# A fused state-space and mixture-of-experts layer: the token's base travels in the routing table

## What was changed

A table row grows from 136 to 264 numbers: `x1`, the normalized token, the token number and the logit. The buffers `x1` and `n2` become parts of `rows`. The shared blocks are taken in the order 6 to 15, 0 to 5. For the first ten of these VectorE adds the shared output to `x1` in the row, and only then GpSimd scatters the block's rows; the rows of blocks 0 to 5 are scattered at once, with `x1` alone. VectorE adds the routed result to the first part of the loaded row, which is scattered to the output. Thirteen shared blocks now run ahead of the routed tiles and three behind them. For blocks 0 to 5 ScalarE writes the scaled shared output over `x1`, and six accumulating DMAs add it to the output. The scaling by the score moves from VectorE to ScalarE, the result from ScalarE to VectorE. The tile map and the splitting of the routed weights come later in VectorE's loop.

```diff
-ROW = 136
+ROW = 264
-EARLY = 12
+LATE = 6
+MIDDLE = 3
+    EARLY = BLOCKS - LATE
+    FIRST = EARLY + MIDDLE
...
-        x1 = sb("x1", [P, NT, D])
         rows = sb("rows", [P, NT, ROW])
+        x1 = rows[:, :, 0:D]
+        n2 = rows[:, :, D:2 * D]
...
+        def block_of(b):
+            return (b + LATE) % BLOCKS
...
             for k in range(4):
-                sp.wait_ge(s_scattered[k], 16 * NT // 4)
+                sp.wait_ge(s_first_rows[k], 16 * LATE * BT // 4)
+                sp.wait_ge(s_scattered[k], 16 * EARLY * BT // 4)
             for j in range(TILES):
                 load_tile(j)
...
+            def late_base(b):
+                n = block_of(b)
+                act.wait_ge(s_o, b + 1)
+                if b == EARLY:
+                    for k in range(4):
+                        act.wait_ge(s_first_rows[k], 16 * LATE * BT // 4)
+                run(x1[:, n * BT:(n + 1) * BT, :], down_bank[b % 2][:].rearrange("p (t d) -> p t d", t=BT), ACT.Copy,
+                    scale=o_scale[:, 0:1]).then_inc(s_late, 1)
...
+            def tile_scale(j):
+                k = j % XRING
+                act.wait_ge(s_score, j // 2 + 1)
+                for s in range(SH):
+                    last = run(x_in[k][:, s, D:2 * D], x_in[k][:, s, D:2 * D], ACT.Copy, scale=score[:, k, s:s + 1])
+                last.then_inc(s_scaled, 1)
...
-            def routed_result(j):
-                k = j % XRING
-                act.wait_ge(r_o, j + 1)
-                after(act, s_stored[k], 16 * SH * (j // XRING))
-                run(result[k], down_bank[j % 2][:, 0:SLOTS], ACT.Copy, scale=o_scale[:, 0:1]).then_inc(r_out, 1)
...
-                if b == 3:
+                if b == 5:
                     tile_map()
-                if b in (4, 6, 8):
-                    routed_weights_lo(b // 2 - 2)
+                if b in (7, 8, 9):
+                    routed_weights_lo(b - 7)
...
+            def routed_result(j):
+                own = x_in[j % XRING][:, :, 0:D]
+                dve.wait_ge(r_o, j + 1)
+                v.scalar_tensor_tensor(out=own, in0=down_bank[j % 2][:, 0:SLOTS].rearrange("p (s d) -> p s d", s=SH),
+                                       scalar=o_scale[:, 0:1], in1=own, op0=ALU.mult, op1=ALU.add).then_inc(r_out, 1)
...
-            for i in range(NT):
-                scatter_row(i)
+            for i in range(LATE * BT):
+                scatter_row(i, s_first_rows[i % 4])
+            for b in range(EARLY):
+                pool.wait_ge(s_base, b + 1)
+                for t in range(BT):
+                    scatter_row(block_of(b) * BT + t, s_scattered[t])
...
-                                         result[k][:, P * s:P * (s + 1)], None).then_inc(s_stored[k], 16)
-
-            def add_base(b):
-                pool.wait_ge(s_base, b + 1)
-                g.dma_start(out_tiles[:, b * BT:(b + 1) * BT, :], x1[:, b * BT:(b + 1) * BT, :],
+                                         x_in[k][:, s, 0:D], None).then_inc(s_stored[k], 16)
+
+            def add_late(b):
+                n = block_of(b)
+                pool.wait_ge(s_late, b - EARLY + 1)
+                g.dma_start(out_tiles[:, n * BT:(n + 1) * BT, :], x1[:, n * BT:(n + 1) * BT, :],
                             accum_op=ALU.add).then_inc(s_out, 16)
...
-            for b in range(BLOCKS):
-                add_base(b)
-            pool.wait_ge(s_out, 16 * BLOCKS)
+            for b in range(EARLY, BLOCKS):
+                add_late(b)
+            pool.wait_ge(s_out, 16 * LATE)
```

More of the change, by code:

```diff
@@ L81, in sem @@
             return ctx.enter_context(nc.semaphore(name))
-        x1 = sb("x1", [P, NT, D])
         rows = sb("rows", [P, NT, ROW])
+        x1 = rows[:, :, 0:D]
+        n2 = rows[:, :, D:2 * D]
+        row_id = rows[:, :, 2 * D]
+        row_top = rows[:, :, 2 * D + 1]
         n2T_hi = sb("n2T_hi", [P, T], F16)
@@ L149, in block_kernel @@
         x_in = [x_ring[:, k] for k in range(XRING)]
-        result = [w_line[:, XRING * SH * ROW + SLOTS * k:XRING * SH * ROW + SLOTS * (k + 1)] for k in range(XRING)]
         xT_hi = [sb(f"xT_hi{k}", [P, SLOTS], F16) for k in range(XTRING)]
@@ L205, in block_kernel @@
         s_scattered = [sem(f"rows_scattered{k}") for k in range(4)]
+        s_first_rows = [sem(f"late_rows_scattered{k}") for k in range(4)]
         s_count, s_map = sem("expert_counts_ready"), sem("tile_map_steps")
@@ L208, in block_kernel @@
         s_hh, s_hl, s_o, s_base = sem("sh_hidden_hi"), sem("sh_hidden_lo"), sem("sh_down"), sem("sh_base")
+        s_late = sem("sh_late_ready")
         s_out = sem("output_stored")
@@ L262, in _ @@
             for k in range(4):
-                sp.wait_ge(s_scattered[k], 16 * NT // 4)
+                sp.wait_ge(s_first_rows[k], 16 * LATE * BT // 4)
+                sp.wait_ge(s_scattered[k], 16 * EARLY * BT // 4)
             for j in range(TILES):
                 load_tile(j)
-            sp.wait_ge(s_out, 16 * BLOCKS)
+            sp.wait_ge(s_out, 16 * LATE)
         @block.tensor
@@ L308, in transpose_n2 @@
                     i = q * PT + BT * b + t
-                    last = nc.tensor.transpose(bank[5 + b][:, P * t:P * (t + 1)], rows[:, i, 0:D], identity)
+                    last = nc.tensor.transpose(bank[5 + b][:, P * t:P * (t + 1)], n2[:, i, :], identity)
                 last.then_inc(s_t2, 1)
@@ L349, in shared_gate_up @@
             def shared_gate_up(b):
-                tok = slice(b * SEQ, (b + 1) * SEQ)
+                tok = slice(block_of(b) * SEQ, (block_of(b) + 1) * SEQ)
                 for c in range(FC):
@@ L362, in shared_down @@
                 pe.wait_ge(s_hl, b * FC + FC)
-                after(pe, s_base, b - 1)
+                after(pe, s_base, min(b - 1, EARLY))
+                after(pe, s_late, b - 1 - EARLY)
                 for t in range(BT):
@@ L378, in transpose_tile @@
                 for s in range(SH):
-                    last = nc.tensor.transpose(tile_bank[j % 2][:, P * s:P * (s + 1)], x_in[j % XRING][:, s, 0:D], identity)
+                    last = nc.tensor.transpose(tile_bank[j % 2][:, P * s:P * (s + 1)], x_in[j % XRING][:, s, D:2 * D], identity)
                 last.then_inc(s_xt, 1)
@@ L445, in _ @@
             pe.wait_ge(s_x1, PAIRS * 2)
-            for b in range(EARLY):
+            for b in range(FIRST):
                 shared_gate_up(b)
@@ L462, in _ @@
             load_expert(0)
-            shared_down(EARLY - 1)
+            shared_down(FIRST - 1)
             transpose_tile(0)
             transpose_tile(1)
-            pe.wait_ge(s_silu, EARLY * FC)
-            pe.wait_ge(s_hid, EARLY * FC)
+            pe.wait_ge(s_silu, FIRST * FC)
+            pe.wait_ge(s_hid, FIRST * FC)
             for j in range(TILES):
@@ L472, in _ @@
                 if j == 0:
-                    pe.wait_ge(s_base, EARLY)
+                    pe.wait_ge(s_late, MIDDLE)
                 if j >= 2:
@@ L477, in _ @@
                     load_expert(j + 1)
-            for b in range(EARLY, BLOCKS):
-                if b == EARLY:
+            for b in range(FIRST, BLOCKS):
+                if b == FIRST:
                     pe.wait_ge(r_silu, TILES)
@@ L484, in _ @@
                 shared_gate_up(b)
-                if b == EARLY:
+                if b == FIRST:
                     routed_down(TILES - 1)
                     pe.wait_ge(r_out, TILES)
-                if b > EARLY:
+                if b > FIRST:
                     shared_down(b - 1)
@@ L523, in norm2 @@
                     i = q * PT + t
-                    last = run(rows[:, i, 0:D], x1[:, i, :], ACT.Identity, bias=nb2[q % 2][:, t:t + 1],
+                    last = run(n2[:, i, :], x1[:, i, :], ACT.Identity, bias=nb2[q % 2][:, t:t + 1],
                                scale=r2[q % 2][:, t:t + 1])
@@ L581, in tile_score @@
                     act.wait_ge(s_xin[i % XRING], 16 * (i // XRING + 1))
-                run(tanh[:, of, :], x_ring[:, of, :, D + 1], ACT.Tanh, scale=l_scale[:, 0:1]).then_inc(s_tanh, 1)
+                run(tanh[:, of, :], x_ring[:, of, :, 2 * D + 1], ACT.Tanh, scale=l_scale[:, 0:1]).then_inc(s_tanh, 1)
                 act.wait_ge(s_tanh, j // 2 + 1)
-                after(act, s_scaled, j + len(tiles) - XRING)
                 run(score[:, of, :], tanh[:, of, :], ACT.Identity, bias=half[:, 0:1], scale=0.5).then_inc(s_score, 1)
+            def tile_scale(j):
[4 more added lines that the diff above has]
+                last.then_inc(s_scaled, 1)
             def tile_hi(j):
@@ L600, in routed_hi @@
                 run(hid_hi[j % HRING][:], hid[j % 2][:], ACT.Copy).then_inc(r_hh, 1)
-            def routed_result(j):
-                k = j % XRING
-                act.wait_ge(r_o, j + 1)
-                after(act, s_stored[k], 16 * SH * (j // XRING))
-                run(result[k], down_bank[j % 2][:, 0:SLOTS], ACT.Copy, scale=o_scale[:, 0:1]).then_inc(r_out, 1)
-            for b in range(EARLY + 1):
```

(75 more changed lines are left out.)

## What the kernel has to compute

```python
n1 = layernorm(x)
h_t = a * h_{t-1} + B @ n1_t                # scan over the sequence, a = diagonal(A)
x1 = x + C @ h + D * n1
n2 = layernorm(x1)
shared = swiglu(n2, shared_gate, shared_up, shared_down)
logits = n2 @ gate_w.T
e = argmax(logits); score = sigmoid(max(logits))
routed = swiglu(score * n2, r_gate[e], r_up[e], r_down[e])   # one expert for each token
out = x1 + shared + routed
```

## The kernel as it stood

| | |
|---|---|
| time, median of 3 runs | 323.78 us (322.55 to 324.17) |
| profiled execution, time and span | 324.12 us, span 322.3 us |
| busy: PE, DVE, ACT, POOL | 233.6, 241.7, 202.9, 168.7 us |
| 230 to 270 us, routed stage: PE, DVE, ACT, POOL busy | 38.11, 32.87, 32.85, 30.85 us of 40 |
| 190 to 270 us: ACT result copy (L606), 32 times | 15.0 us busy, mean 470 ns |
| last routed VectorE instruction (L933) ends | 274.1 us |
| last shared base (L883) ends | 293.1 us |

### Profiler output for the unedited kernel

How to read it: one execution, slowest core, us unless ns; L and a number is a source line. 1 busy time by engine, 2 the same in 40 slices (tenths; PEclk the granted TensorE clock), 3 DMA queues, 4 the chain that set the end, 5 groups by cost and what they waited for, 6 DMA issues and landing times. The chain is left out here.

```text
span 322.3 us, 7124 instructions
## 1 busy us (share of the span) xinstructions
PE 233.6 (72%) x2210; PEld 171.1 (53%) x2210; DVE 241.7 (75%) x698; ACT 202.9 (63%) x446; POOL 168.7 (52%) x165
## 2 busy tenths in 40 slices
PE   0754939659796398698895999978999899981000
PEld 0433626346465164455564998867888787551000
DVE  4799986798976779999986899767888796681000
ACT  2554798898875664355563898677878797660000
POOL 1000000037767777778100277777777777769941
PEclk9999897998979699979998999999999999999555
DMA  7997000001111111331051022433333321119994
GB/s 237 395 291 222 3 1 2 0 16 57 52 54 52 53 54 63 121 121 45 28 150 52 10 85 78 119 93 116 99 106 108 104 67 48 53 44 116 178 180 46
DMA packets 28276, 30.00 MB, mean 93 GB/s; under 512 B 3920, under 2 KB 25296, under 8 KB 27696
## 3 DMA queue, kind: packets, MB, share of 16 engines
q0 software_dynamic: 12992, 13.77, 19.5%
q1 hardware_dynamic: 15248, 15.77, 16.5%
HBM read 15.76 MB, written 15.99 MB: 99 GB/s over the span
## 5 line engine op out<-in xcount | busy, mean ns | idle before, releaser
L985 POOL DMA_INDIRECT out<-w_full x78 | 81.3, 1043 | 51.8 <-ACT w_full L606 29.5
L969 POOL DMA_INDIRECT table<-rows,place x64 | 65.2, 1018 | 81.2 <-DVE place L745 62.3
L402 PE MATMUL bank<-xT_hi,w_split 128*128 128x256 f16 x156 | 43.2, 277 | 0.0
L403 PE MATMUL bank<-xT_lo,w_split 128*128 128x256 f16 x156 | 43.1, 276 | 0.0
L404 PE MATMUL bank<-xT_hi,w_split 128*128 128x256 f16 x156 | 43.1, 276 | 0.0
L416 PE MATMUL bank<-w_split,hid_hi 128*128 x156 | 29.7, 220 | 5.4 <-DVE hid_lo L933 5.0
L570 ACT ACTIVATE n1T<-bank,g_scale 128x512 f32<-128x512 f32 x32 | 21.8, 687 | 16.7 <-PE bank L358 16.7
L524 ACT ACTIVATE rows<-x,nb,r 128x128 f32<-128x128 f32 x64 | 25.5, 480 | 9.8 <-DVE nb L702 9.8
L926 DVE SCALAR_TENSOR_TENSOR hid<-bank,h_scale,n1T 128x512 f32<-128x512 f32 x39 | 29.3, 750 | 1.7 <-PE bank L404 1.7
L870 DVE SCALAR_TENSOR_TENSOR hid<-bank,h_scale,n1T 128x512 f32<-128x512 f32 x32 | 23.3, 747 | 8.5 <-ACT n1T L570 6.3
L933 DVE TENSOR_TENSOR hid_lo<-hid,hid_hi 128x512 f16<-128x512 f32 x39 | 27.1, 696 | 2.9 <-ACT hid_hi L600 2.8
(11 more groups left out here) (126 smaller groups left out, 640.3 us busy)
## 6 DMA issues: line engine op xcount, KB each, us to landing
w_full<-table SPq DMA_DIRECT2D x39, 136.0 KB, 2.2
x<-in_x SPq DMA_DIRECT2D x8, 512.0 KB, 7.7
out<-x POOLq DMA_DIRECT2D x16, 256.0 KB, 9.9
w_full<-in_weights SPq DMA_DIRECT2D x3, 1152.0 KB, 10.2
out<-w_full POOLq DMA_INDIRECT x78, 2.4
table<-in_pads SPq DMA_DIRECT2D x1, 1088.0 KB, 9.5
table<-in_pads SPq DMA_DIRECT2D x8, 136.0 KB
table<-rows,place POOLq DMA_INDIRECT x64, 2.3
```

Of the source, the lines that this page charges most:

```text
L402: mm(o, w_of(kind, e, 0, c), xT_hi[k][:], start=True, stop=False)
L403: mm(o, w_of(kind, e, 0, c), xT_lo[k][:], start=False, stop=False)
L969: g.indirect_dma_start(table[:, :], bass.IndirectOffsetOnAxis(ap=place[:, i:i + 1], axis=0), rows[:, i, :], None).then_inc(s_scattered[i % ...
L985: g.indirect_dma_start(out[:, :], bass.IndirectOffsetOnAxis(ap=x_in[k][:, s, D:D + 1].bitcast(I32), axis=0), result[k][:, P * s:P * (s + 1 ...
```

## Measured

The edit hardly moved the run time (-0.37%).

The kernel went from 323.1 us (median of 39 runs, 320.95 to 326.62) to 321.82 us (39 runs, 320.07 to 324.65). The ratio is 0.9963, with a 95% interval of 0.9947 to 0.9979: a gain of about 0.4%, small and real, where 313 us had been forecast. The profiled execution took 320.48 us, with a span of 318.6 us.

The account below looks back on a forecast made before the run. GpSimd was taken to pace the routed stage (2.69 us a tile) and the closing accumulations. 324 - 20 (fewer accumulations) + 8 (later start) + 0 to 4 (longer stage) gave near 313 us, range 306 to 320.

Parts of the forecast that it names:

- the 20 us to be gained at the end: End of kernel: cutting GpSimd's sixteen accumulations into the output to six saves 20 us on the chain that ended last.
- the 8 us to be lost at the start: Start of routed stage: forty row scatters wait for the shared base, so the stage begins 7 to 8 us later.
- 33 us times 6/16: End of kernel: six accumulations at the same rate as sixteen need about 12 us, 20 us less.
- The row scatters behind the base: Before routed stage: 5.2 us a block, as far apart as bases; last ends near 173 us, first tile loaded near 180.
- The thirteenth block: Before routed stage: shared loop, one block longer, ends at about 176 us and no longer sets the stage's start.
- ScalarE's longer list in a tile: Routed stage: 2.7 to 2.8 us a tile, up to 4 us more; strongest slower case 3.2 us, about 329 us.
- The chain to the end: After the first tile's load: routed compute ends near 287 us, last base at 302, its accumulation landed by 310.

## Looking back

### Why the prediction of 313 us was wrong

The main cause: the gain at the end is real, but the routed stage starts 12 us later and so ends 10 us later. Two terms of the forecast sum were mis-sized: the 20 us to be gained at the end measured 16.4, and the 8 us to be lost at the start measured 11.6 at the first score (183.92 us, before 172.33). With only the ten accumulations left out of the kernel before, it took 307.2 us beside 323.62 us, 16.4 us less. The full change took 321.8 us. The profiles put the difference of the two at the start: the first result scatter begins at 195.21 us in place of 183.37 us, and the span is 11.6 us longer. The result scatters took about 103 to 105 us from first to last in every kernel measured, so what is lost ahead of the first is lost at the end.

Point by point:

- **The accumulations, forecast at 20 us less.** The direction and the place were right, the size off: 16.4 us. The forecast took 33 us times 6/16. Only the stretch in which data flow scales that way, about 25.5 us for sixteen and 10.5 us for six; some 9 us around it, from the wait for the last scatter to the time behind the last data, were there with sixteen and again with six, though not made up of the same waits. The Trainium skill, page "DMA: Bandwidth & Descriptors", section "Anatomy of one DMA — SWDGE (gpsimd) path", also splits a DMA's time into a fixed part and one that grows with the bytes. The trace agrees in so far as only the stretch with data shrank; the rest of this ending, 9 us seen from the core, is larger than the page's roughly 2 us for one DMA and holds waits of GpSimd besides.
- **The row scatters behind the base.** It was forecast that forty scatters would follow the bases as they came, end near 173 us and have the first tile loaded near 180. GpSimd stood idle for 19.9 us until 120.2 us, had work from then on, and ended at 177.8 us; the first score came at 183.92 us. The bases came as forecast, the last at 167.0 us for 166. The step that failed is the length of the list of scatters: 57.6 us, 1.44 us a scatter, not 1.3, so that eight scatters and not four were left when the last base was there. An unheld scatter takes 0.97 us and 0.30 us of issue, as before; three held by VectorE's weight operations account for 4.5 us of the excess (2.18 + 2.62 + 2.61 - 3 times 0.97), and ten more, of 1.07 to 1.44 us, each ended 0.84 to 0.85 us behind VectorE's subtraction for the low fp16 part of the hidden values. With the weight operations cut into short pieces the list still took 56.4 us and the kernel 321.35 us. With two blocks fewer waiting for the base, the list ended 10.5 us earlier, the first score 5.9 us earlier, and the kernel took 318.6 us, in spite of two more accumulations.
- **The thirteenth block.** The forecast said that with the change it no longer sets the start. That held: with twelve ahead in its place the first score stayed at 184.30 us and the time rose to 325.38 us (the kernel before beside it took 322.39), since a fourth late block then ends the work. It counts once the list is short: with eight blocks waiting, going from thirteen ahead to twelve moved the score from 178.03 to 173.84 us and the time from 318.6 to 315.52 us (the kernel before took 323.62 beside the first and 322.39 beside the second).
- **ScalarE's longer list in a tile.** Forecast were 2.7 to 2.8 us a tile and up to 4 us over the stage; measured were 2.66 us, and the stage from first to last result scatter was 103.1 us, before 104.8. With the two scalings moved behind the silu the tiles ran at 2.36 us, the last late base came 2.75 us earlier, and the time stayed at 321.87 us, because GpSimd's result scatters did not end earlier: they began 2.3 us later in this order and took 102.8 us.
- **The chain to the end.** The forecast chain had the first tile loaded at 180 us, routed compute done at 287, the last late base at 302 and its accumulation landed by 310. The profile shows 183.9 us, 292.8, 308.1 and 318.6 for the end of the span. Step by step, 3.9 us were missed at the start, 1.9 in the routed stage (108.9 us for 107), 0.3 in the late blocks and 2.5 behind the last base: 8.6 us in all.

The two measures of the price, 14.6 us by medians and 11.6 us by profiled spans, differ, as far as the runs tell, because the profiled runs lie at opposite ends of their spreads: 308.8 us, the slowest, for the kernel with six accumulations, and 320.48 us, below the median, for the changed one.

### What to carry to other kernels

When data are made to ride along with an earlier transfer, that transfer can only start when they are ready: look at what the issuing engine did before, count the work that now stands behind the new wait, and ask whether it still ends before the stage that needs it. Here that list, 57.6 us long behind the first base, gave back most of a gain of 16 us, and moving two blocks back to the other side of it was worth more than the whole change had been. When the number of final transfers is cut, scale only the stretch in which data flow: the waits around it took 9 us here with sixteen and with six.

### What the runs showed of the hardware

- The preparation of an indirect scatter of 128 rows took GpSimd 0.97 us with rows of 544 bytes and with rows of 1056 bytes; the landing went from 2.3 to 2.5 us (medians).
- A scatter that GpSimd prepares while VectorE runs the long weight operation (2.34 us) ends 0.84 to 0.86 us after that operation, in all three cases of the kernel after; two of 1.93 and 2.42 us stand beside the same operation in the kernel before and end 0.83 to 0.84 us after it. The subtraction of 0.69 us, also with two inputs in SBUF, does the same: ten scatters of 1.07 to 1.44 us in the kernel after end 0.84 to 0.85 us after it. The Trainium skill, page "SBUF — State Buffer", section "Who interferes with whom", says that GpSimd and VectorE share a pair of SBUF ports which one of them holds for a whole instruction. The long scatters of this case agree with it. With the weight operations cut into pieces of 0.4 us the longest scatter took 1.69 us: it started under a piece and ended 0.84 us after the subtraction that followed the piece without a gap.
- With six accumulations the DMA engines showed nothing from the last data to the end of the span, 5.5 us; in the kernel before, where the last one was issued alone, it was 1.9 us. What fills this time no run here shows.
- In the kernel before GpSimd waited 6.3 us ahead of the sixteenth accumulation (309.53 to 315.88 us), until the data of the others had passed; with six left there was no such wait.
- TensorE stood idle for 7.8 us ahead of the first tile in the kernel after (to 185.33 us), and its granted clock from 185.3 to 188 us was 0.50 of full speed, the lower level of 1.2 GHz. The first tile's twelve matmuls followed each other every 0.21 us, and from 190.6 us on, at the full 2.4 GHz, every 0.11 us: about 1.2 us for the tile. This is no part of the late start, as the kernel before paid it too: after an idle stretch of about 1.4 us (172.2 to 173.6 us) its first tile's twelve matmuls also came every 0.21 us, at a granted clock of 0.50 from 175.5 to 177.9 us.
